# Blocks of a graph layer worked off inside the gather pass, in ascending order of their steps

## The chip, the cores and the metric

The kernel runs on one core of one Trainium2 chip. The metric is the device time of one execution in microseconds (us). Five engines run their own instruction streams and wait for one another on semaphores: PE (TensorE, matmuls), DVE (VectorE), ACT (ScalarE), POOL (GpSimd) and SP (SyncE, which here only starts transfers).

## The reference

The input is a table of 6250 rows of 256 numbers and a list of 106,250 edges, sorted by the row they point to (`dst`). Two layers follow. Layer 0 is a two-step graph attention network and a slice-attention block, both with residuals. Layer 1, which the change is about, is two graph isomorphism (GIN) convolutions on the feature-normed table, then a dense row layer:

```python
def _gin_conv(x, src, dst, n, W1, b1, gamma, beta, W2, b2):
    agg = jax.ops.segment_sum(x[src], dst, num_segments=n)
    h = x + agg
    h = jax.nn.relu(_batchnorm(h @ W1 + b1, gamma, beta))
    return jax.nn.relu(h @ W2 + b2)
```

The batch norm needs the mean and variance of every column of `h @ W1 + b1` over all 6250 rows, so the second half of a convolution can start only when the first half is done for every row. All numbers are fp32.

## The kernel before

The rows stand in 49 blocks of 128 (the last has 106 rows). `core.arena` in SBUF holds the table by block (`NB * D` columns from the start, a block's own 256 columns) and, from column `AGG0` on, each block's sum over its edges (`ACW` columns each).

`plan_steps` cuts the sorted edges into tiles of 128. A *step* is one tile in one block: a tile that straddles a border is taken once for each block it touches. That gives some 880 steps, in the order of the blocks; `step_idx` holds the 128 source rows of each step, `step_dst` the place within its block to which each edge goes, `step_same` is 1 where a step belongs to the block of the step before (0 starts a new sum), and `step_at` is the arena column of the block's sum. `plan_steps` works in SBUF and PSUM with short chains of DVE operations, each with a `drain` behind it, and matmuls that spread results over partitions.

`edge_pass` runs over the steps in 110 groups of `GS = 8`. It is called four times: `e1` and `e2` for the attention layers (`attend=True`, much more work for each step), `e3` and `e4` for the two GIN convolutions (`attend=False`). In `e3` and `e4`:

- ACT copies the group's row numbers into a ring of four (`idx_ring`, L1082), three groups ahead.
- POOL starts one indirect transfer for each step (L842): 128 rows of 1 KB from the table in HBM into a ring of four groups (`work`). It waits at the first step of a group until PE has used up the group four before (`sums_done[GS - 1]`).
- DVE makes the group's 0/1 selection matrices with one comparison of 128x1024 numbers (`select`, L864).
- PE multiplies selection and gathered rows (L1044, one sum of 128x256 per step, in three banks of PSUM), once all rows of the group have landed.
- DVE adds that sum to the block's place in the arena (L904), one addition for each step, in order, each waiting for the one before. The columns are read from `step_at` into registers, a group at a time (L887).

Then `gin_layer` runs, in two program blocks. The first half goes over pairs of blocks: DVE adds table and sum (L1750), PE turns the result (L1776), ACT copies it out of PSUM (L1803), PE multiplies by `w_a` (L1788), ACT adds the bias and writes the hidden rows over the sums' part of the arena (L1809), DVE takes `bn_stats` of them (L1757). At the end come `bn_aggr` (L1763) and the addition of epsilon (L1765), and only then scale and shift are known. The second half: ACT takes scale, shift and relu (L1854), PE multiplies by `w_b` (L1910), DVE adds the bias (L1880), ACT takes relu (L1861), and SP stores the rows (`n1`) or loads the rows of the residual `x2_rows` (`n2`, L1838), each load after `r_set` of its pair.

The loops are written with `unrolled`: some slots at the head and the tail written out, and a hardware loop of a few slots between them. Within a slot each engine has its part of several groups or blocks, with an offset.

Of the kernel before, what the change touches and what calls it, by code (L numbers as in the profile page):

```python
# [6 lines left out]
F32 = mybir.dt.float32  # L7
BF16 = mybir.dt.bfloat16
I32 = mybir.dt.int32
# [5 lines left out]
D = 256  # L15
# [26 lines left out]
DEEP = 7  # L42
ARENA = 25700
# [36 lines left out]
class Core:  # L80


    def __init__(self, nc, stack):
        self.nc, self.stack = nc, stack
        self.arena = self.sb("arena", [P, ARENA])
        self.work = self.sb("work", [P, RING * GS * ROW1])
# [11 lines left out]
        self.step_at = self.sb("step_at", [1, SK], I32)  # L98
        self.er = self.sb("er", [P, H1, NB])
# [5 lines left out]
        self.idx_ring = self.sb("idx_ring", [P, RING, GS], I32)  # L105
        self.psum = stack.enter_context(nc.psum_tensor("psum", [P, 4096], F32))
# [50 lines left out]
def plan_steps(nc, core, src, dst):  # L157
# [16 lines left out]
    below = scratch(NB)  # L174
    bound, bound_i = scratch(1), scratch(1, I32)
# [10 lines left out]
    with ExitStack() as st:  # L186
# [27 lines left out]
        def _(dve):  # L214
            nc.vector.memset(below[:, 0:1], 0.0)
            dve.wait_ge(edges_in, 32)
# [17 lines left out]
        @block.tensor  # L234
        def _(pe):
            pe.wait_ge(counted, 1)
            nc.tensor.matmul(core.bank(0, 1)[0:NB, :], below[0:EP, 0:NB], core.ones[0:EP, 0:1], start=True, stop=True)

            nc.tensor.matmul(core.bank(3, 1)[0:1, :], disorder[0:EP, :], core.ones[0:EP, 0:1], start=True, stop=True)


    with ExitStack() as st:
        reached_set, brow_summed = sems(nc, st, "reached_set brow_summed")
# [3 lines left out]
        def _(dve):  # L247
            nc.vector.tensor_copy(bound_i[0:NB, :], core.bank(0, 1)[0:NB, :])
            nc.vector.tensor_scalar(core.unordered[:], core.bank(3, 1)[0:1, :], 1.0, None, ALU.min)
            dve.drain()  # L250
            nc.vector.tensor_single_scalar(tile_i[0:NB, 0:1], bound_i[0:NB, :], P.bit_length() - 1, ALU.arith_shift_right)
            dve.drain()
            nc.vector.tensor_copy(blk_off[0:NB, 0:1], tile_i[0:NB, 0:1])
            dve.drain()
            nc.vector.tensor_tensor(bound[0:NB, :], blk_off[0:NB, 0:1], core.part[0:NB, :], ALU.add)
            dve.drain()
            nc.vector.tensor_scalar(reached[0:NB, :], k_idx[0:NB, :], bound[0:NB, 0:1], None, ALU.is_ge)\
                .then_inc(reached_set, 1)
            dve.wait_ge(brow_summed, 1)
            nc.vector.tensor_scalar(brow, core.psum[:, 512:512 + 2 * 512].rearrange("p (a k) -> p a k", a=2)  # L260
                                    [:, :, 0:SK // 2], -1.0, None, ALU.add)
            dve.drain()
            nc.vector.tensor_tensor(trow, k_idx, brow, ALU.subtract)
# [8 lines left out]
        @block.tensor  # L272
        def _(pe):
            pe.wait_ge(reached_set, 1)
# [1429 lines left out]
def gin_layer(nc, core, name, wa, ba, gamma, beta, wb, bb, table=None, x2_rows=None):  # L1704
# [4 lines left out]
    w_a = core.hot[:, 0, 0:2 * D].rearrange("p (k n) -> p k n", k=2)  # L1709
    w_b = core.hot[:, 0, 2 * D:4 * D].rearrange("p (k n) -> p k n", k=2)  # L1710
    vecs = core.hot[:, 1, 0:6].rearrange("p (v k) -> p v k", v=3)
    bias = core.hot[:, 1, 8:8 + D]
    agg = core.hot[:, 1, 300:304].rearrange("p (k n) -> p k n", k=2)
    scale, shift, std = (core.hot[:, 1, 304 + 2 * n:306 + 2 * n] for n in range(3))
    stats = core.hot[:, 2, 0:2 * PAIRS * 6].rearrange("p (k q n) -> p k q n", k=2, q=PAIRS)
    u = core.work[:, 0:4 * D].rearrange("p (r n) -> p r n", r=4)

    ut = core.work[:, 4 * D:8 * D].rearrange("p (r k n) -> p r k n", r=2, k=2)
    rt = core.work[:, 8 * D:12 * D].rearrange("p (r k n) -> p r k n", r=2, k=2)

    def hidden(q, k, n=None):

        return core.arena[:, cols(q, 2 * D, AGG0 + k * blocks(q) * P, n or blocks(q) * P)]

    def width(q):
        return TAIL if isinstance(q, int) and q == PAIRS - 1 else D
# [3 lines left out]

    with ExitStack() as st:
        weights_in, u_set, u_turned, ut_copied, product, hid_set, stats_set = sems(
            nc, st, " ".join(f"{name}_{n}" for n in "weights_in u_set u_turned ut_copied product hid_set stats_set".split()))
        block = st.enter_context(nc.Block())

        @block.sync
        def _(sp):
            for t, a in ((w_a, wa.rearrange("(k p) n -> p k n", p=P)), (w_b, wb.rearrange("(k p) n -> p k n", p=P)),
                         (vecs[:, 0], ba), (vecs[:, 1], gamma),
                         (vecs[:, 2], beta), (bias, bb.partition_broadcast(P))):  # L1740
                sp.dma_start(t, a).then_inc(weights_in, 16)

        @block.vector
        def _(dve):
            def slot(s, c, t):
                if in_range(s, 0, PAIRS):

                    ge(dve, u_turned, 2 * (s - 1))
                    for i in range(blocks(s)):
                        nc.vector.tensor_tensor(u[:, 2 * c + i], core.arena[:, cols(s, 2 * D, i * D, D)],  # L1750
# [11 lines left out]
            for k in range(2):  # L1762
                nc.vector.bn_aggr(agg[:, k], stats[:, k])  # L1763
# [246 lines left out]
```

## Time and profile before

| | us |
|---|---|
| median of 3 runs | 5860.35 (5856.4 to 5873.81) |
| span of the profiled execution | 7506.3 |
| passes `e1`, `e2` in it, first gather to last | 1867.1, 1685.6 |
| passes `e3`, `e4` in it, first gather to last | 1313.2, 1311.5 |
| first halves of `gin_layer` in it | 70.3, 71.4 |

Nothing but its span is on record of the profiled execution's own time. It is 1646 us longer than the median of the runs, which had no profiler. Durations are read from it, and a comparison with the runs has to say where those 1646 us lie. Times stand from the start of the span; "busy" leaves out register, branch, semaphore and DMA-issuing instructions, and an indirect transfer of POOL is its instruction, not the movement of the data.

### The profile page before, as it was taken

The page shows a single profiled execution, that of the slowest core. Times are in us where ns is not written, and L with a number is a line of the kernel's source. Part 1 is how long each engine was busy: PE and PEld are TensorE (multiplying, and loading weights), DVE is VectorE, ACT ScalarE, POOL GpSimd, SP SyncE. Part 2 cuts the span into 40 slices and gives each one's busy share as a digit, 9 for nine tenths or more (in the row PEclk, how much of TensorE's full clock was granted, in tenths as well). Part 3 has the DMA queues.
Part 4 walks back from the last instruction along what each step waited for, and adds up shares of the span by engine and source line. Part 5 has one row for each costly group of instructions (what it writes and reads, how often), then busy time and mean ns, then how long its engine had stood idle before and what let it go on. Part 6 is the DMA issues. An engine that isn't in the chain of part 4 may idle for free. (4 is left out here: it accounts for less than half of the span.)

```text
span 7506.3 us, 86034 instructions
## 1 busy us (share of the span) xinstructions
PE 4150.2 (55%) x18333; PEld 2761.1 (37%) x18333; DVE 3876.8 (52%) x10890; ACT 2164.0 (29%) x6875; POOL 3679.3 (49%) x3694
## 2 busy tenths in 40 slices
PE   2555555555564555555555974555555755555558
PEld 1344444444443333333332462222222522222236
DVE  5555555655564555555556763444434444344346
ACT  0455555555533334333432220000000400000004
POOL 1344444444415445444442206666766166666651
PEclk8666677777786777777777986766666866677679
DMA  2222222222213333333332033333333133332222
GB/s 68 84 76 75 78 77 78 78 78 78 78 60 92 84 84 85 85 86 85 85 86 73 6 105 87 86 87 86 90 89 87 62 87 89 87 87 86 86 74 71
DMA packets 285595, 601.88 MB, mean 80 GB/s; under 512 B 70343, under 2 KB 143621, under 8 KB 285526
## 3 DMA queue, kind: packets, MB, share of 16 engines
q0 software_dynamic: 169408, 465.22, 22.9%
q1 hardware_dynamic: 106038, 126.74, 5.3%
q10 hardware_dynamic: 10080, 9.18, 0.4%
q8 instruction: 22, 0.36, 0.0%
q14 instruction: 47, 0.39, 0.0%
HBM read 554.68 MB, written 46.19 MB: 80 GB/s over the span
## 5 line engine op out<-in xcount | busy, mean ns | idle before, releaser
L842 POOL DMA_INDIRECT work<-rows_gat,idx_ring x1760 | 1748.3, 993 | 2089.1 <-ACT arena L1116 1298.9
L842 POOL DMA_INDIRECT work<-rows_gin,idx_ring x1760 | 1771.8, 1007 | 1227.2 <-issue 1012.9
L1044 PE MATMUL psum<-work,hot 128*128 128x256 f32 x3520 | 1400.9, 518 | 1295.5 <-issue 836.3
L1044 PE MATMUL psum<-arena,hot 128*128 128x258 f32 (+1 forms) x3520 | 1284.6, 501 | 1369.2 <-DVE arena L904 1270.7
L904 DVE SCALAR_TENSOR_TENSOR arena<-arena,step_same,psum 128x256 f32 x1760 | 845.1, 480 | 1575.3 <-remote 544.8
L1044 PEld LDWEIGHTS psum<-work,hot 128*128 128x128 f32 x3520 | 730.1, 240 | 1966.3 <-issue 1419.2
L1044 PEld LDWEIGHTS psum<-arena,hot 128*128 128x128 f32 x3520 | 779.9, 246 | 1677.9 <-DVE arena L904 845.3
L904 DVE SCALAR_TENSOR_TENSOR arena<-arena,psum 128x129 f32 (+1 forms) x2640 | 955.5, 390 | 845.9 <-remote 610.7
L1093 ACT ACTIVATE arena<-hot,arena 128x128 f32<-128x128 f32 x2640 | 793.3, 387 | 412.6 <-issue 382.0
L1116 ACT ACTIVATE arena<-work,arena 128x129 f32<-128x129 f32 (+1 forms) x2640 | 891.9, 425 | 11.1
L1082 ACT COPY idx_ring<-step_idx 128x8 int32 (+1 forms) x444 | 84.7, 193 | 2597.3 <-DMA work<-rows_gin,idx_ring 2494.5
L1029 PE MATMUL psum<-ident,arena 128*128 128x128 f32 x2640 | 611.1, 420 | 291.4 <-DVE arena L918 218.4
L1029 PEld LDWEIGHTS psum<-ident,arena 128*128 128x128 f32 x2640 | 548.5, 227 | 404.4 <-issue 291.5
L864 DVE TENSOR_TENSOR hot<-iota_col,step_dst 128x1024 f32<-128x1024 f32 x440 | 537.2, 1222 | 8.2 <-PEq L1619 5.4
L918 DVE TENSOR_REDUCE arena<-psum 128x8 f32<-128x1024 f32 (+1 forms) x440 | 399.6, 950 | 6.0 <-PE psum L1029 3.7
L987 DVE TENSOR_TENSOR arena<-work,psum 128x16 f32<-128x16 f32 (+1 forms) x220 | 36.2, 165 | 698.5 <-remote 688.0
L1110 ACT ACTIVATE arena<-arena 128x16 f32<-128x16 f32 (+1 forms) x220 | 46.7, 212 | 839.7 <-DVE arena L1005 829.4
L1127 ACT ACTIVATE arena<-arena 128x16 f32<-128x16 f32 (+1 forms) x220 | 44.9, 204 | 572.2 <-DVE arena L983 552.8
L1067 PEld LDWEIGHTS psum<-arena 128*128 128x128 bf16 x5280 | 158.3, 96 | 94.7 <-issue 58.3
L1067 PE MATMUL psum<-arena 128*128 128x4 bf16 (+1 forms) x5280 | 166.1, 164 | 35.1 <-issue 29.2
L512 PE MATMUL psum<-hot,work 128*128 128x260 f32 (+2 forms) x588 | 154.8, 388 | 0.0
L1352 POOL TENSOR_TENSOR work<-work 128x512 f32<-128x512 f32 (+1 forms) x49 | 64.2, 1311 | 144.5 <-DVE work L1322 144.5
(236 smaller groups left out, 3301.3 us busy)
## 6 DMA issues: line engine op xcount, KB each, us to landing
arena<-dl_rows SPq DMA_DIRECT2D x220, 256.0 KB
work<-rows_gat,idx_ring POOLq DMA_INDIRECT x1760
work<-rows_gin,idx_ring POOLq DMA_INDIRECT x1760
rows_gat<-work SPq DMA_DIRECT2D x49, 130.0 KB, 1.8
rows_gat<-work SPq DMA_DIRECT2D x49, 129.0 KB, 2.1
x_rows<-arena ACTq DMA_DIRECT2D x49, 128.0 KB, 2.2
work<-x_rows SPq DMA_DIRECT2D x49, 128.0 KB, 2.1
x_rows<-arena SPq DMA_DIRECT2D x49, 128.0 KB, 1.9
```

The lines of the kernel that those rows point to most:

```text
L512: last = nc.tensor.matmul(core.bank(4 + r, width), turned[:, r, k], weights[k], start=(k == 0), stop=(k == 1))
L842: nc.gpsimd.indirect_dma_start(ring[:, c, j], None, table, bass.IndirectOffsetOnAxis(ap=idx_ring[:, c, j:j + 1], axis=0)).then_inc(rows_in ...
L864: nc.vector.tensor_tensor(pick[:, q], core.iota_col[:].unsqueeze(1).to_broadcast([P, GS, P]), core.step_dst[:, cols(g, GS)].unsqueeze(2).t ...
L904: nc.vector.scalar_tensor_tensor(own, own, keep, sums(j)[:, h * unit:(h + 1) * unit], ALU.mult, ALU.add).then_inc(added[j], 1)
L918: nc.vector.tensor_reduce(top.rearrange("p j h -> p (j h)")[:, a * (G4 // 2):(a + 1) * (G4 // 2)], turned[:, (c - 1) % TURNED].rearrange(" ...
L1029: last = nc.tensor.transpose(turned[:, c % TURNED, n * P:(n + 1) * P], masked[:, j, h], core.ident[:])
L1044: nc.tensor.matmul(sums(j), pick[:, (c - 2) % RING, j], rhs, start=True, stop=True)\
L1067: last = nc.tensor.matmul(at_edge[:, j], pick_t[:, (c + 1) % 2, j], known[:, (c + 1) % 2, i, j], start=(i == 0), stop=(i == 2))
L1082: nc.scalar.copy(idx_ring[:, q], core.step_idx[:, cols(g, GS)]).then_inc(idx_set, 1)
L1093: last = nc.scalar.activation(masked[:, j, h], pick[:, q, j], ACT.Copy, scale=lift[:, q, j, h:h + 1])
L1116: last = nc.scalar.activation(weighted[:, r, j, h * unit:(h + 1) * unit], ring[:, (c - 2) % RING, j, h * unit:(h + 1) * unit], ACT.Copy, s ...
L1352: nc.gpsimd.tensor_tensor(total[0:rows], total[0:rows], sw[0:rows, c % 2], ALU.add).then_inc(totalled, 1)
```

## The change

The steps stand in another order: `plan_steps` sorts the 49 blocks by the number of their steps, smallest first, with the last block (the short one) always last. The rank of each block comes from a comparison of all keys with one another, by a few matmuls and comparisons; `order_at` keeps the arena columns of the block at each place of the order. All four passes take the steps in this order.

`e3` and `e4` are now made by a new function, `gin_edges`, in 98 groups of `GE = 9` steps (49 turns of 18, 882 steps). Since the average block has no more than 18 steps and the smallest come first, the block at place b is complete after turn b at the latest. So each turn of two groups also takes one block through the first half: DVE adds table and sum, PE turns it, ACT copies, PE multiplies by `w_a`, ACT adds the bias and writes the hidden rows over the block's own table rows, DVE takes two `bn_stats` of 128 columns. The offsets between these steps are 3, 4, 4, 5, 5 and 7 groups after the first group of the block's turn. The selection matrices have a ring of two instead of four and are made one group ahead. The weights, the bias and the small vectors are loaded at the start of the pass into places that the attention layers no longer need (`GinPlaces`, views of `er_parts` and `er_steps`).

`gin_layer` keeps only its second half, reads the hidden rows from their new place, and its loads of `x2_rows` no longer wait for `r_set`.

```diff
@@ constants
+GE = 9
+NGE = 2 * NB
+RGE = 4
+assert NGE * GE >= E // P + NB
@@ plan_steps, second block, DVE
+            nc.vector.tensor_scalar(smaller[0:NB, :], core.bank(4, NB)[0:NB, :], key[0:NB, 0:1], 0.0, ALU.is_lt, ALU.add,
+                                    accum_out=rank[0:NB, :])
...
+            nc.vector.tensor_scalar(core.order_at[:, :, 0:1].rearrange("o b n -> o (b n)"), core.bank(7, NB)[0:1, :], float(D), None,
+                                    ALU.mult)
@@ plan_steps, second block, PE
+            nc.tensor.matmul(core.bank(4, NB)[0:NB, :], core.ones[0:NB, 0:NB], key_diag[0:NB, :], start=True, stop=True)\
+                .then_inc(keys_wide, 1)
...
+            nc.tensor.matmul(core.bank(5, 2)[0:NB, :], smaller[0:NB, :], block_tile[0:NB, :], start=True, stop=False)
+            nc.tensor.matmul(core.bank(5, 2)[0:NB, :], takes_prev[0:NB, :], shrink[0:NB, :], start=False, stop=True)
+            nc.tensor.matmul(core.bank(6, 1)[0:NB, :], later[0:NB, :], size[0:NB, :], start=True, stop=True)
+            nc.tensor.matmul(core.bank(7, NB)[0:1, :], core.part[0:NB, 0:1], takes[0:NB, :], start=True, stop=True)\
+                .then_inc(ranked, 1)
...
-                last = nc.tensor.matmul(core.bank(1 + a, SK // 2), core.ones[0:NB, :],
-                                        reached[0:NB, a * (SK // 2):(a + 1) * (SK // 2)], start=True, stop=True)
+                half = reached[0:NB, a * (SK // 2):(a + 1) * (SK // 2)]
+                nc.tensor.matmul(core.bank(1 + a, SK // 2), block_wide[0:NB, :], half, start=True, stop=True)
+                last = nc.tensor.matmul(core.bank(4 + a, SK // 2)[0:1, :], steps_by[0:NB, 1:2], half, start=True, stop=True)
@@ the new function
+def gin_edges(nc, core, name, table, wa, ba, gamma, beta, wb, bb):
...
+        def _(pool):
+            def slot(s, c, t):
+                pool.wait_ge(idx_set, s + 1)
+                ge(pool, sums_done[GE - 1], s - RGE + 1)
+                pool.nop(nofuse=True)
+                for j in range(GE):
+                    nc.gpsimd.indirect_dma_start(
+                        ring[:, c, j], None, table,
+                        bass.IndirectOffsetOnAxis(ap=idx_ring[:, c, j:j + 1], axis=0)).then_inc(rows_in[c], 16)
+            unrolled(pool, NGE, RGE, slot, 4, 2)
...
+            def select(g, q):
+                ge(dve, sums_done[GE - 1], g - 1)
+                nc.vector.tensor_tensor(
+                    pick[:, q], core.iota_col[:].unsqueeze(1).to_broadcast([P, GE, P]),
+                    core.step_dst[:, cols(g, GE)].unsqueeze(2).to_broadcast([P, GE, P]), ALU.is_equal)\
+                    .then_inc(pick_set, 1)
+            def slot(s, c, t):
+                if in_range(s, 0, NGE - 1):
+                    select(s + 1, (c + 1) % 2)
+                if in_range(s, 0, NGE):
+                    same = core.step_same[:, cols(s, GE)]
+                    at = nc.values_load_multi_w_load_instructions(
+                        core.step_at[0:1, cols(s, GE)], engines=[mybir.EngineType.DVE], min_val=AGG0, max_val=ARENA - ACW,
...
+                    for j in range(GE):
+                        dve.wait_ge(sums_done[j], s + 1)
+                        ge(dve, added[(j - 1) % GE], s + 1 if j else s)
+                        own = core.arena[:, 0:ARENA][:, bass.ds(at[j], D)]
+                        nc.vector.scalar_tensor_tensor(own, own, same[:, j:j + 1], sums(j), ALU.mult, ALU.add)\
+                            .then_inc(added[j], 1)
+                if c % 2 == 0:
+                    return
+                if in_range(s, 3, 2 * NB + 3):
+                    b = place(s, t, c, 3)
...
+                        own_at, agg_at = nc.values_load_multi_w_load_instructions(
+                            core.order_at[0:1, bass.ds(b, 1), :].rearrange("o b n -> o (b n)"),
...
+                    ge(dve, added[GE - 1], min(s, NGE - 1) + 1 if isinstance(s, int) else s + 1)
+                    ge(dve, u_turned, b - 1)
+                    nc.vector.tensor_tensor(here.u[:, (c - 3) // 2 % 2], own, agg, ALU.add).then_inc(u_set, 1)
+                if in_range(s, 7, 2 * NB + 7):
+                    b = place(s, t, c, 7)
...
+                    dve.wait_ge(hid_set, b + 1)
+                    dve.nop(nofuse=True)
+                    for k in range(2):
+                        nc.vector.bn_stats(here.stats[:, k, bass.ds(b, 1)].rearrange("p o n -> p (o n)"),
+                                           hidden[:, k * P:k * P + n])
+            select(0, 0)
+            unrolled(dve, SLOTS, RGE, slot, 8, SLOTS - NGE + 2)
...
+        def _(pe):
+            def slot(s, c, t):
+                if in_range(s, 0, NGE):
+                    pe.wait_ge(pick_set, s + 1)
+                    pe.wait_ge(rows_in[c], (t + 1) * 16 * GE)
+                    for j in range(GE):
+                        ge(pe, added[(j - 3) % GE], s + 1 if j >= 3 else s)
+                        nc.tensor.matmul(sums(j), pick[:, c % 2, j], ring[:, c, j], start=True, stop=True)\
+                            .then_inc(sums_done[j], 1)
+                if c % 2 == 0 and in_range(s, 4, 2 * NB + 4):
+                    b = place(s, t, c, 4)
+                    pe.wait_ge(u_set, b + 1)
+                    ge(pe, ut_copied, b)
+                    for k in range(2):
+                        last = nc.tensor.transpose(core.bank(0, D)[:, k * P:(k + 1) * P],
+                                                   here.u[:, (c - 4) // 2 % 2, k * P:(k + 1) * P], core.ident[:])
+                    last.then_inc(u_turned, 1)
+                if c % 2 == 1 and in_range(s, 5, 2 * NB + 5):
+                    b = place(s, t, c, 5)
...
+                    pe.wait_ge(ut_copied, b + 1)
+                    ge(pe, hid_set, b)
+                    for m in range(2):
+                        for k in range(2):
+                            last = nc.tensor.matmul(core.bank(1, D)[:, m * P:(m + 1) * P], here.w_a[:, k, m * P:(m + 1) * P],
+                                                    here.ut[:, (c - 5) // 2 % 2, k], start=(k == 0), stop=(k == 1))
+                    last.then_inc(product, 1)
+            unrolled(pe, SLOTS, RGE, slot, 8, SLOTS - NGE + 2)
...
+            def slot(s, c, t):
+                if in_range(s, 0, NGE - 3):
+                    ge(act, rows_in[(c + 3) % RGE], turn(t, c, -3, RGE) * 16 * GE)
+                    stage(s + 3, (c + 3) % RGE)
+                if c % 2 == 0 and in_range(s, 4, 2 * NB + 4):
+                    b = place(s, t, c, 4)
+                    act.wait_ge(u_turned, b + 1)
+                    ge(act, product, b - 1)
+                    nc.scalar.activation(here.ut[:, (c - 4) // 2 % 2].rearrange("p k n -> p (k n)"), core.bank(0, D), ACT.Copy)\
+                        .then_inc(ut_copied, 1)
+                if c % 2 == 1 and in_range(s, 5, 2 * NB + 5):
+                    b = place(s, t, c, 5)
...
+                    act.wait_ge(product, b + 1)
+                    act.nop(nofuse=True)
+                    for m in range(2):
+                        last = nc.scalar.activation(hidden[:, m * P:(m + 1) * P], core.bank(1, D)[:, m * P:(m + 1) * P],
+                                                    ACT.Identity, bias=here.vecs[:, 0, m:m + 1])
+                    last.then_inc(hid_set, 1)
+            for g in range(3):
+                stage(g, g)
+            act.wait_ge(weights_in, 96)
+            unrolled(act, SLOTS, RGE, slot, 8, SLOTS - NGE + 2)
@@ gin_layer
+    def hidden(q, k, n):
+        return core.arena[:, cols(q, 2 * D, 0, n * D)].rearrange("p (b k e) -> p b k e", b=n, k=2)[:, :, k]
...
-                    sp.wait_ge(r_set, q + 1)
...
+                        act.nop(nofuse=True)
```

## Rows read from the trace of the kernel before

**Rows 1.** Page, part 5, the four passes' gathers.

```profile
L842 POOL DMA_INDIRECT work<-rows_gat,idx_ring x1760 | 1748.3, 993 | 2089.1 <-ACT arena L1116 1298.9
L842 POOL DMA_INDIRECT work<-rows_gin,idx_ring x1760 | 1771.8, 1007 | 1227.2 <-issue 1012.9
```

**Rows 2.** Windows: e1, e2, e3, first half, second half, e4, its end, first half.

```profile
core 0: us, PE busy (x) PEld busy (x) DVE busy (x) ACT busy (x) POOL busy (x), PEclk, DMA share, GB/s
...
245.10:2112.20 1867.10, 1022.60 (x5988) 804.55 (x5988) 1085.86 (x3826) 1081.23 (x3761) 911.13 (x880) 0.69 0.29 78
...
2254.70:3940.30 1685.60, 870.25 (x5126) 625.95 (x5126) 874.44 (x2878) 659.14 (x2041) 837.12 (x880) 0.74 0.33 86
...
4507.00:5820.20 1313.20, 694.04 (x1727) 361.55 (x1728) 531.60 (x971) 21.10 (x107) 884.57 (x880) 0.68 0.31 88
...
5833.20:5903.50 70.30, 59.59 (x298) 46.67 (x298) 37.44 (x103) 33.85 (x75) 0.00 (x0) 0.95 0.04 10
5903.50:5964.90 61.40, 49.11 (x196) 37.54 (x196) 23.15 (x55) 44.55 (x104) 0.04 (x1) 0.92 0.31 105
5964.90:7276.40 1311.50, 682.58 (x1722) 354.97 (x1722) 529.86 (x967) 21.11 (x107) 887.18 (x880) 0.69 0.30 88
...
7295.10:7366.50 71.40, 60.34 (x298) 48.01 (x298) 37.41 (x102) 34.08 (x75) 0.00 (x0) 0.93 0.03 9
```

**Rows 3.** Timeline of POOL in e3, two gathers in a row.

```profile
5814.14 0.95 POOL L842 DMA_INDIRECT work<-rows_gin,idx_ring  x1 [0.30 <-issue]
5815.39 0.95 POOL L842 DMA_INDIRECT work<-rows_gin,idx_ring  x1 [0.30 <-issue]
```

**Rows 4.** Timeline of DVE in e3: late additions, additions at their pace, a selection.

```profile
5801.82 0.48 DVE L904 SCALAR_TENSOR_TENSOR arena<-arena,step_same,psum 128x256 f32 x1 [3.73 <-issue]
5806.02 0.48 DVE L904 SCALAR_TENSOR_TENSOR arena<-arena,step_same,psum 128x256 f32 x1 [3.72 <-DMA arena<-dst_rows]
5806.74 0.48 DVE L904 SCALAR_TENSOR_TENSOR arena<-arena,step_same,psum 128x256 f32 x1 [0.24 <-remote]
...
5815.24 0.48 DVE L904 SCALAR_TENSOR_TENSOR arena<-arena,step_same,psum 128x256 f32 x1 [0.20 <-DVE arena L904]
5815.64 1.22 DVE L864 TENSOR_TENSOR hot<-iota_col,step_dst 128x1024 f32<-128x1024 f32 x1
```

**Rows 5.** Timeline of the end of the first half behind e3, all engines.

```profile
5896.89 0.41 DVE L1750 TENSOR_TENSOR work<-arena 128x256 f32<-128x256 f32 x1
...
5897.44 0.41 PE L1776 MATMUL psum<-ident,work 128*128 128x128 f32 x2
...
5898.24 0.38 ACT L1803 ACTIVATE work<-psum 128x256 f32<-128x256 f32 x1
...
5899.62 1.52 ACT L1809 ACTIVATE arena<-psum,hot 128x256 f32<-128x256 f32 x4 [0.99 <-PE psum L1788]
5900.49 1.12 DVE L1757 BATCH_NORM_STATS2 hot<-arena 128x6 f32<-128x256 f32 x4 [1.35 <-ACT arena L1809]
5901.64 1.52 DVE L1763 BATCH_NORM_AGGREGATE hot<-hot 128x2 f32<-128x150 f32 x2
5903.25 0.17 DVE L1765 TENSOR_SCALAR hot<-hot 128x2 f32<-128x2 f32 x1
```

**Rows 6.** Source line of the register loads, 4507.0 to 5833.2 (ns min/median/max).

```profile
L887 DVEq TENSOR_LOAD <-step_at x109: 594/598/612, 4533.3 to 5827.2; - x109
```

**Rows 7.** Groups of plan_steps' second block, 66 to 80 us.

```profile
L276 PE MATMUL psum<-arena,ones 49*128 49x448 f32 x4 | 3.4, 991 | 2.0 <-DVE arena L257 2.0
...
L251 DVE TENSOR_SCALAR arena<-arena 49x1 int32<-49x1 int32 x1 | 0.1, 146 | 0.1
```

**Rows 8.** Timeline of e3, a selection and the gather beside it.

```profile
5002.46 1.22 DVE L864 TENSOR_TENSOR hot<-iota_col,step_dst 128x1024 f32<-128x1024 f32 x1
5002.55 1.95 POOL L842 DMA_INDIRECT work<-rows_gin,idx_ring  x1 [0.31 <-issue]
```

More of the change, by code:

```diff
@@ L215, in _ @@
             nc.vector.memset(below[:, 0:1], 0.0)
+            nc.vector.memset(below[:, NB:NB + 1], float(EC))
+            nc.vector.tensor_scalar(place_key[0:NB, :], core.part[0:NB, :], float(NB - 1), float(1 << 20), ALU.is_ge, ALU.mult)
+            dve.drain()
+            nc.vector.tensor_tensor(place_key[0:NB, :], place_key[0:NB, :], core.part[0:NB, :], ALU.add)
             dve.wait_ge(edges_in, 32)
@@ L1701, in _ @@
             unrolled(pe, CHUNKS, 2, add_squares, 2, 1)
-def gin_layer(nc, core, name, wa, ba, gamma, beta, wb, bb, table=None, x2_rows=None):
-    PAIRS = -(-NB // 2)
[L1709 to L1726, printed above, removed]
-    def blocks(q):
-        return 1 if isinstance(q, int) and q == PAIRS - 1 else 2
-    with ExitStack() as st:
-        weights_in, u_set, u_turned, ut_copied, product, hid_set, stats_set = sems(
-            nc, st, " ".join(f"{name}_{n}" for n in "weights_in u_set u_turned ut_copied product hid_set stats_set".split()))
@@ L1737, in _ @@
         def _(sp):
[L1738 to L1740 removed]
+            for t, a in ((here.w_a, wa.rearrange("(k p) n -> p k n", p=P)), (here.w_b, wb.rearrange("(k p) n -> p k n", p=P)),
+                         (here.vecs[:, 0], ba), (here.vecs[:, 1], gamma),
+                         (here.vecs[:, 2], beta), (here.bias, bb.partition_broadcast(P))):
@@ L1812, in _, with stage @@
-            unrolled(act, PAIRS + 1, 2, slot, 2, 3)
+            def stage(g, q):
+                nc.scalar.copy(idx_ring[:, q], core.step_idx[:, cols(g, GE)]).then_inc(idx_set, 1)
+            def slot(s, c, t):
[10 more added lines that the diff above has]
+                    b = place(s, t, c, 5)
+                    if isinstance(s, int) and b == LAST:
+                        hidden = core.arena[:, LAST * D:NB * D]
+                    else:
+                        own_at, = nc.values_load_multi_w_load_instructions(
+                            core.order_at[0:1, bass.ds(b, 1), 0:1].rearrange("o b n -> o (b n)"),
+                            engines=[mybir.EngineType.Activation], min_val=0, max_val=(NB - 1) * D,
+                            skip_runtime_bounds_check_because="a place in the order is one of NB blocks")[1]
+                        hidden = core.arena[:, bass.ds(own_at, D)]
+                    act.wait_ge(product, b + 1)
[4 more added lines that the diff above has]
+                    last.then_inc(hid_set, 1)
@@ new lines, in _, with gin_layer, blocks @@
+            for g in range(3):
+                stage(g, g)
+            act.wait_ge(weights_in, 96)
+            unrolled(act, SLOTS, RGE, slot, 8, SLOTS - NGE + 2)
+def gin_layer(nc, core, name, table=None, x2_rows=None):
+    PAIRS = -(-NB // 2)
+    here = GinPlaces(core)
+    w_b, vecs, bias, agg, scale, shift, std = (here.w_b, here.vecs, here.bias, here.agg, here.scale, here.shift, here.std)
+    rt = core.work[:, 8 * D:12 * D].rearrange("p (r k n) -> p r k n", r=2, k=2)
+    def hidden(q, k, n):
+        return core.arena[:, cols(q, 2 * D, 0, n * D)].rearrange("p (b k e) -> p b k e", b=n, k=2)[:, :, k]
+    def blocks(q):
+        return 1 if isinstance(q, int) and q == PAIRS - 1 else 2
```

174 lines of the change are left out of this document (111 added, 63 removed).

## Prediction

> **What bounds the kernel now.** I read the page's costliest groups first: the two lines of indirect transfers are the longest, 3520 of them with about 1.0 us of POOL each [rows 1]. So the four passes come first, and the windows cut the span into them [rows 2]. They show that POOL is busy for two thirds of `e3` and `e4`, PE and DVE for about half, and that POOL rests in the first half of `gin_layer` behind each pass. What POOL does when nothing holds it is in the timeline: one gather begins every 1.25 us, 0.95 busy and 0.30 between [rows 3]. 880 of them would take 1103 us; the pass takes 1313.2.
>
> The difference has two parts. 884.6 us of busy time is 49 more than 880 x 0.95: some gathers are longer. What is left of the window behind busy time and 880 gaps of 0.30 is 1313.2 - 884.6 - 264 = 164.6 us, in which POOL waits for a free place in the ring. The same sum gives 160.3 us for `e4`, 692.0 for `e1` and 584.5 for `e2` [rows 2]. The cause is seen on DVE: additions follow one another after 0.20 to 0.24 us of rest when things go well, and in stretches after 3.7 us, one after the other [rows 4].
>
> These waits are 1601 us together, and the profiled execution is 1646 us above the median of the runs. I conclude that the runs have hardly any of them, and that without the profiler all four passes go at POOL's pace: 7506.3 - 1601.4 is 5905, within 0.8% of 5860.35. I sum changes in the profile's durations without these waits and set them against the median.
>
> At that pace two groups before the change hold POOL for 2 x (8 x 1.25 + 0.45) = 20.9 us (the 0.45 is 49 us of long gathers over 110 groups). DVE needs 16 x 0.70 for additions and 2 x 1.22 for selections [rows 4], 13.6 us. It is free for 7.3 us of every 20.9, PE and ACT for longer.
>
> **The change, part by part.**
>
> *Removed: both first halves.* 70.3 + 71.4 = 141.7 us [rows 2], at whose end nothing else runs.
>
> *Their work goes under the gathers.* POOL hides it. Per two groups DVE now has 18 x 0.70 + 2 x 1.37 (the selection grows from 1024 to 1152 numbers) + 0.41 for table plus sum + two `bn_stats` of 128 columns at 0.28 [rows 5] + two register loads at 0.60 [rows 6] + some 0.4 of waits: 17.9 us, against 2 x (9 x 1.25 + 0.57) = 23.6 of POOL. 5.7 us are left. PE's two transposes and its product take about 1.5 us per two groups and ACT's copy and bias about 1.1, both well inside. So I cost it at nothing. If the cover were gone, each us that DVE exceeds POOL by costs 49 us a pass.
>
> The added waits are in order of time. DVE's `bn_stats` of block b stands two groups behind the ACT write that it waits for, and the additions queued behind it belong to rows already landed. ACT's bias write waits for PE in its slot, and behind it stands the copy of row numbers for a group that POOL reaches about three groups later. PE's product waits for an ACT copy made a group before. None should show.
>
> *Left over at the end.* The last two blocks can only go through after the last addition. The last single block before took from 5896.89 to 5903.42, 6.5 us [rows 5]. The block ahead of it adds one round from copy to bias write, 5898.24 to 5901.14, 2.9 us. A register load adds 0.6, and `bn_aggr` over 294 instead of 150 numbers something between 0 and 1.5, of which I take 0.5: it is a short instruction, nearer to its fixed cost. That is 10.5 us a layer, +21.0.
>
> *More steps.* 882 gathers for 880, twice: 4 x 1.25 = +5.0. The last group has nine additions for eight, 2 x 0.70 = +1.4.
>
> *The plan.* Ten more short DVE steps with their drains: 0.15 busy each [rows 7], 0.22 with the drain, 2.2 us. PE's spread over the steps doubles from four passes of 3.4 us in all [rows 7] to eight, +3.4. Five small matmuls and two crossings between the engines, about 2.4. Sum +8, between 5 and 12. It lies on the path: everything waits for the plan.
>
> *Selections against gathers.* A gather that begins while the selection runs is held: 1.95 us in place of 0.95 beside a selection of 1.22 [rows 8]. Over the pass that was 0.45 us a group. The loss goes with the square of the selection's length if phases are mixed: 0.45 x (1.37/1.22)^2 = 0.57, by 98 groups 56 us against 49. I take +6 a pass, +12. The ends are a selection that never meets a gather's start, -49 a pass (`e2`'s 837.1 us of busy time is that case [rows 2]), and one that always meets it at the worst moment, 98 x 1.37 = 134, +85 a pass. I take the mixed value because the groups of `e3` and `e4` as profiled give it.
>
> The addition of table and sum also reads two SBUF operands, and the trace of the pass does not show it beside a gather. Its bounds are 0 and 49 x 0.41 = 20 us a pass. By chance alone it meets a start with 0.41/1.25 and then holds it for half its length: 0.07 x 49 = 3.4 us, +7 for both.
>
> On these two terms the Trainium skill (SBUF — State Buffer, Who interferes with whom) says that a `tensor_tensor` with both inputs in SBUF takes only the read side of the port pair that VectorE shares with GpSimd, and infers that the writing of descriptors is not held by it. By that rule both terms would be nothing and the sum 19 us lower, about 5756. The held gather of 1.95 us speaks against it here.
>
> *Second half.* Hidden rows are read from another place at the same size. An added no-op on ACT for each block costs 0 to 0.1 us; 98 x 0.025 = +2.5. The loads of `x2_rows` start earlier, but DVE was not waiting for them: nothing. `e1` and `e2` do the same number of steps in another order: nothing.
>
> **Sum.** -141.7 + 21.0 + 5.0 + 1.4 + 8 + 12 + 7 + 2.5 = -84.8 us. 5860.35 - 84.8 = 5775 us.
>
> **Rivals.**
>
> *Late additions decide (slower).* DVE's cover falls from 7.3 to 5.7 us for two groups. In the profiled `e3` two groups took 1313.2/55 = 23.9 us against 13.6 of DVE's own work, so lateness there was about 10 us. If the runs carry part of it, the part up to 7.3 is hidden today. From 5.7 on it shows, at 98 us per us for both passes; the gain is used up at 5.7 + 85/98 = 6.6. At 7.3 the price is 157 - 85 = +72, 5932 us. For it: the stretches of 3.7 us exist [rows 4]. Against: the window between 6.6 and 7.3 is small. Chance 0.06.
>
> *Selections fall on gathers.* The selection now stands ahead of a group's additions, and in every second slot behind the block's work; its phase against POOL is set anew. At the worst moment always, and the block addition too, it costs 85 x 2 - 12 + 33 = 191 us more than I took, 5966 us; the gain is used up when each group loses 0.43 us more. Halfway is 5870. For it: gathers of 1.95 us occur [rows 8]. Against: the mean over 110 groups is far below that. Chance 0.10. The Trainium skill (the same page and section) has a lock that whoever comes first holds for a whole instruction, which would price it so.
>
> *Selections miss the gathers.* 49 + 6 a pass less, 5775 - 110 = 5665 us. For it: `e2` [rows 2]. Chance 0.08.
>
> *Nothing is hidden.* If the block's chain holds DVE at each second slot for the 1.43 us that a block took before (70.3/49) and longer, the pass grows by what the first half lost: 5860 us. Against: 5.7 us of cover. Chance 0.04.
>
> *My forecast:* 0.72.
>
> **The numbers.** Around 5775 the collisions alone move the time by some 50 us either way, the tail and the plan by 8. I give 5705 to 5845, which leaves out most of the miss case and the upper half of the two slow ones. Less than 0.3% (18 us) could not be told from no change. Faster by more: nearly all of my forecast, the miss case and half of the collision case, 0.84. Same: 0.07. Slower: 0.09.
>
> **What would show it.** In the new profile: no stretch without gathers between a pass's last addition and the second half beyond some 11 us; 882 gathers at 1.25 us where POOL isn't held; DVE's `bn_stats` and block additions between the additions, with no idle time before them that ends on ACT; the plan's second block about 8 us longer. Ring waits will be there again under the profiler, perhaps more of them, so the profiled span may fall by less than the runs. I am wrong if POOL's busy time per gather rises well above 1.01 us, or if the runs show lateness that the profile lets me ascribe to the profiler.

## The result, and the profile after

The changed kernel takes 5847.01 us (5837.89 to 5855.22, twelve runs), the kernel before 5864.85 us beside it (twelve runs): a ratio of 0.9969, 95% interval 0.9959 to 0.9979. The gain is 18 us. The prediction said 85, and its range ended at 5845. The profiled execution took 5846.38 us, its span 5844.5. One execution of the kernel before, of 21 beside the first experiments, took 9626.57 us where the others took 5858.52 to 5872.58; it is left out of the ratios, and what stretched it is not known, since no trace of it was kept.

The profiled execution of before was stretched by late additions [rows 2, 4]; that of after is not. So the kernel before was profiled once more as it stands (5861.53 us, ratio 0.9997, 0.9987 to 1.0007; span 5855.4); below, "before" is that profile.

> The kernel before once more, for a profile that no late completion stretches. Theory A (selections now fall on gathers): its third and fourth pass take 1105 to 1125 us from first to last gather, with at most 20 us of gather time above 0.95 us per gather, against 1169 us and 65 us after. Theory B (a pass is as long in both, the time went elsewhere): both passes at about 1165 us, and the 100 us are missing in the stretches between the passes.

The passes came out at 1126 us with 22 us of gather time above 0.95 us each: a little beyond theory A's figures, and far from theory B's 1165.

The four passes in windows, each from its first gather's start to its last one's end, columns as in [rows 2]; first the kernel before:

```profile
244.30:1403.40 1159.10, 785.58 (x6000) 581.39 (x6000) 1068.42 (x3843) 1067.17 (x3771) 867.79 (x880) 0.94 0.47 126
1540.10:2677.40 1137.30, 778.45 (x5166) 510.12 (x5167) 875.86 (x2901) 652.26 (x2050) 869.50 (x880) 0.88 0.48 128
3236.60:4362.90 1126.30, 702.11 (x1744) 520.84 (x1744) 542.26 (x981) 21.11 (x107) 858.44 (x880) 0.69 0.36 102
4506.20:5632.40 1126.20, 700.34 (x1744) 519.93 (x1744) 542.55 (x981) 21.11 (x107) 858.31 (x880) 0.69 0.36 102
```

and the kernel after:

```profile
252.50:1422.40 1169.90, 804.18 (x5999) 599.44 (x6000) 1073.21 (x3843) 1068.38 (x3771) 880.85 (x880) 0.92 0.46 125
1562.10:2698.20 1136.10, 756.55 (x5159) 492.27 (x5160) 877.41 (x2901) 652.30 (x2050) 868.12 (x880) 0.91 0.49 128
3259.20:4429.00 1169.80, 680.55 (x2208) 505.22 (x2208) 585.59 (x1107) 56.53 (x235) 901.23 (x882) 0.77 0.35 99
4511.90:5681.80 1169.90, 678.84 (x2208) 507.04 (x2208) 588.36 (x1108) 56.52 (x235) 901.38 (x882) 0.77 0.35 99
```

Read them as a budget. From the end of `e3` to the start of `e4` were 143.3 us, now 82.9; from the end of `e4` to the end of the span 223.0, now 162.7. That is -120.7 for the two first halves. `e1` starts 8.2 later. `e3` and `e4` are 43.5 and 43.7 longer: +87.2. `e1` and `e2` add 10.8 and -1.2, the stretches behind them 4.8 together. The sum is -10.9, and by that the two spans differ; the medians of the runs differ by 18.

So the hidden work was hidden, and three quarters of the gain was given back inside the two passes that hide it. What is longer there is POOL's own busy time, not its waits. Waits of POOL for 3265 to 4425 us of after (engine, what it waited for, total, times, longest):

```profile
POOL work L1830 <- issue: 253.3, 831, 0.3
POOL work L1830 <- PE psum L1911: 12.2, 40, 0.3
```

These are the 0.30 us between one gather and the next, and nothing else. The page's groups of after, for [rows 1]:

```profile
L1830 POOL DMA_INDIRECT work<-rows_gin,gin_idx x1764 | 1802.6, 1022 | 849.8 <-issue 739.8
...
L1841 DVE TENSOR_TENSOR hot<-iota_col,step_dst 128x1152 f32<-128x1152 f32 x196 | 264.5, 1350 | 20.0 <-issue 11.9
```

A gather that nothing holds takes 0.947 us here (the mean with selections out of the way, below). By that `e3`'s gathers were held 858.44 - 880 x 0.947 = 25 us, 0.23 a group, and are now held 901.23 - 882 x 0.947 = 66 us, 0.67 a group. 82 of the 87 us are this, for both passes; four gathers more are the other 5.

The timeline shows how, for [rows 8]. In before, two turns:

```profile
3850.59 1.22 DVE L864 TENSOR_TENSOR hot<-iota_col,step_dst 128x1024 f32<-128x1024 f32 x1
3880.36 1.22 DVE L864 TENSOR_TENSOR hot<-iota_col,step_dst 128x1024 f32<-128x1024 f32 x1
...
3851.50 1.13 POOL L842 DMA_INDIRECT work<-rows_gin,idx_ring  x1 [0.30 <-issue]
3880.63 1.77 POOL L842 DMA_INDIRECT work<-rows_gin,idx_ring  x1 [0.30 <-issue]
```

and in after:

```profile
3605.30 1.36 DVE L1841 TENSOR_TENSOR hot<-iota_col,step_dst 128x1152 f32<-128x1152 f32 x1 [0.28 <-issue]
3605.41 2.06 POOL L1830 DMA_INDIRECT work<-rows_gin,gin_idx  x1 [0.30 <-issue]
```

Each held gather of `e3` and `e4` ends 0.81 to 0.83 us after the selection's end, here 3851.81 and 3852.63, 3881.58 and 3882.40, 3606.66 and 3607.47. A gather well under way when a selection starts is not lengthened by it; the next one loses what is left of the selection when it begins, less some 0.13 us (0.947 - 0.82). So the loss follows from where in the gathers' 1.25 us a selection starts. In `e3` of before 67 of 108 selections start 0.2 to 0.4 us behind a gather and cost the next one some 0.1 to 0.2 us; in after 59 of 96 start 0.5 us behind or later, and the 33 at 1.0 to 1.3 us cost 1.0 to 1.1 each.

The end of a pass in after, DVE, for [rows 5]: the last addition, the last rows' `bn_stats`, the two aggregates, the end of the first half.

```profile
4440.30 0.48 DVE L1859 SCALAR_TENSOR_TENSOR arena<-arena,step_same,psum 128x256 f32 x1 [0.20 <-DVE arena L1859]
...
4446.75 0.44 DVE L1892 BATCH_NORM_STATS2 er_steps<-arena 128x6 f32<-128x106 f32 x2 [1.64 <-ACT arena L1966]
4447.27 2.82 DVE L1898 BATCH_NORM_AGGREGATE er_steps<-er_steps 128x2 f32<-128x294 f32 x2
4450.17 0.17 DVE L1900 TENSOR_SCALAR er_steps<-er_steps 128x2 f32<-128x2 f32 x1
```

### The profile page after: what moved, and what is told of

Same layout as the page of the kernel before. It is cut to its first block and busy times, and to the rows that moved or that the text cites. A ratio compares the mean times of both kernels' runs of the same rounds, so it can differ in the third digit from the quotient of the medians.

```text
span 5844.5 us, 87770 instructions
## 1 busy us (share of the span) xinstructions
PE 3680.1 (63%) x18741; PEld 2628.5 (45%) x18741; DVE 3894.2 (67%) x10988; ACT 2146.4 (37%) x6996; POOL 3711.0 (63%) x3698
## 5 line engine op out<-in xcount | busy, mean ns | idle before, releaser
L1830 POOL DMA_INDIRECT work<-rows_gin,gin_idx x1764 | 1802.6, 1022 | 849.8 <-issue 739.8
L1911 PE MATMUL psum<-work,hot 128*128 128x256 f32 x3528 | 1270.4, 526 | 1030.0 <-DMA work<-rows_gin,gin_idx 743.1
L1911 PEld LDWEIGHTS psum<-work,hot 128*128 128x128 f32 x3528 | 899.4, 269 | 1366.2 <-issue 754.7
L1100 PE MATMUL psum<-arena,hot 128*128 128x258 f32 (+1 forms) x3520 | 1068.0, 432 | 293.0 <-DVE arena L960 235.9
L1100 PEld LDWEIGHTS psum<-arena,hot 128*128 128x128 f32 x3520 | 650.1, 207 | 576.8 <-DVE arena L960 353.0
L1085 PE MATMUL psum<-ident,arena 128*128 128x128 f32 x2640 | 445.5, 316 | 392.7 <-DVE arena L974 252.3
L1085 PEld LDWEIGHTS psum<-ident,arena 128*128 128x128 f32 x2640 | 338.8, 161 | 529.1 <-issue 308.0
L1966 ACT ACTIVATE arena<-psum,er_steps 128x128 f32 (+1 forms) x196 | 61.4, 364 | 1271.9 <-PE psum L1931 1271.9
L1841 DVE TENSOR_TENSOR hot<-iota_col,step_dst 128x1152 f32<-128x1152 f32 x196 | 264.5, 1350 | 20.0 <-issue 11.9
L920 DVE TENSOR_TENSOR hot<-iota_col,step_dst 128x1024 f32<-128x1024 f32 x220 | 269.5, 1225 | 0.2
```

Source lines behind the costliest of these rows:

```text
L920: nc.vector.tensor_tensor(pick[:, q], core.iota_col[:].unsqueeze(1).to_broadcast([P, GS, P]), core.step_dst[:, cols(g, GS)].unsqueeze(2).t ...
L1085: last = nc.tensor.transpose(turned[:, c % TURNED, n * P:(n + 1) * P], masked[:, j, h], core.ident[:])
L1100: nc.tensor.matmul(sums(j), pick[:, (c - 2) % RING, j], rhs, start=True, stop=True)\
L1830: nc.gpsimd.indirect_dma_start(ring[:, c, j], None, table, bass.IndirectOffsetOnAxis(ap=idx_ring[:, c, j:j + 1], axis=0)).then_inc(rows_in ...
L1911: nc.tensor.matmul(sums(j), pick[:, c % 2, j], ring[:, c, j], start=True, stop=True)\
```

## The experiments

Theory A: selections hold more gathers than before. Theory B: the passes are longer, or the time is lost, for another reason. Each ratio is to the kernel before, run beside the experiment; its medians beside the four groups of experiments were 5863.73, 5853.95, 5864.43 and 5874.93 us, so experiments from different groups are compared by their ratios.

**One operand out of SBUF, after.** In `gin_edges`:

```diff
-                    pick[:, q], core.iota_col[:].unsqueeze(1).to_broadcast([P, GE, P]),
+                    pick[:, q], core.bank(2, P).unsqueeze(1).to_broadcast([P, GE, P]),
...
+            nc.vector.tensor_copy(core.bank(2, P), core.iota_col[:])
+            dve.drain()
             select(0, 0)
```

> The changed kernel; the column of places that a selection compares with is copied to a free PSUM bank at the start of the two graph layers' passes, so that a selection has one operand in SBUF instead of two; the work is the same. Theory A: the gathers beside selections fall from about 2.0 to about 0.95 us, the third and fourth pass from 1169 to 1105 to 1112 us, the time from 5847 to about 5725 to 5745 us. Theory B: within 10 us of 5847, the passes stay at 1169 us.

5712.73 us, ratio 0.9741 (0.9727 to 0.9755). From this kernel's page and its windows over `e3` and `e4`:

```profile
L1830 POOL DMA_INDIRECT work<-rows_gin,gin_idx x1764 | 1670.7, 947 | 848.7 <-issue 752.6
```

```profile
3258.70:4362.50 1103.80, 681.65 (x2208) 515.61 (x2208) 586.05 (x1107) 56.44 (x235) 835.45 (x882) 0.77 0.37 105
4446.40:5550.00 1103.60, 675.58 (x2208) 499.81 (x2208) 586.93 (x1108) 56.45 (x235) 835.25 (x882) 0.79 0.37 105
```

The selections take as long as before (1.35 us) at the same places, and the 66 us a pass are gone. The gain is 12 us more than theory A's best figure. Theory A holds: it is the second SBUF operand. The block additions are still there and show their price:

```profile
3606.57 0.43 DVE L1877 TENSOR_TENSOR er_steps<-arena 128x256 f32 x1 [0.44 <-DVE arena L1859]
3606.66 1.15 POOL L1830 DMA_INDIRECT work<-rows_gin,gin_idx  x1 [0.30 <-issue]
```

0.2 us for that gather, but few starts are met: under 3 us a pass.

**The same in the kernel before**, in its `e3` and `e4` alone.

> The kernel before with the same edit in its third and fourth pass: places compared with are read from PSUM. Theory A says that these passes hold few gathers already, so it gains 10 to 40 us on 5865 and stays over 5820. If selections held gathers in the kernel before as much as after (theory B's form), it gains about 120 us, to 5745.

5807.50 us, ratio 0.9911 (0.9897 to 0.9925): 56 us, more than theory A's 10 to 40. Its passes are 27 us shorter each, here `e3`:

```profile
3241.00:4340.20 1099.20, 652.10 (x1744) 479.79 (x1744) 542.32 (x981) 21.11 (x107) 831.49 (x880) 0.74 0.37 105
```

So it loses some 0.25 us a group in the runs too, not only in the profile. This kernel and the one before it, run side by side, are 95 us apart (5807.50 to 5712.73): that is what the change is worth where selections hold nothing. Left without its two terms for held gathers, the forecast's sum is 104.

**The order of the steps alone**: `plan_steps` of after, everything else of before.

> The kernel before with the order of the steps alone changed (the plan that sorts blocks ascending); graph layers' passes in groups of six and first halves behind the passes, as before. Theory A: 5 to 15 us slower than before, the plan's cost and two more steps per pass. Theory B in its form that the order of the steps lengthens the passes: 50 to 100 us slower, with the passes of the profile at 1165 us.

5875.49 us, ratio 1.0022 (1.0012 to 1.0031), 12 us slower. Its `e3` and `e4` take 1126.5 and 1126.1 us, as before, in groups of eight with 880 steps (not the groups of six and the two more steps that the expectation has). The order lengthens neither.

**PSUM in all four passes**, the fastest version. `e1` and `e2` get a place in bank 4.

> The changed kernel with the places that selections compare with read from PSUM in all four passes. Theory A (a selection with two SBUF operands holds the gather that it meets, in every pass): the first two passes, whose gathers are 44 and 42 us above 0.947 us each, lose 60 to 80 us on top of the graph layers' gain, 5635 to 5655 us. Rival: the attention passes are paced by ScalarE's weighting rather than by held gathers, less than 20 us more, over 5690 us.

5666.66 us, ratio 0.9681 (0.9668 to 0.9694). That lies between the two figures, and each theory was right for one pass. `e2` goes from 1136.1 to 1103.6 us; `e1` only to 1158.3, though its gathers too are held no longer (832.51 us for 880). Windows of `e1` and `e2`, and POOL's waits in `e1`:

```profile
251.40:1409.70 1158.30, 790.09 (x5992) 586.17 (x5992) 1072.37 (x3842) 1065.72 (x3767) 832.51 (x880) 0.93 0.45 126
1544.70:2648.30 1103.60, 759.32 (x5157) 482.98 (x5157) 881.76 (x2900) 652.23 (x2050) 835.84 (x880) 0.91 0.47 131
```

```profile
POOL work L899 <- issue: 267.4, 834, 0.6
POOL work L899 <- ACT arena L1175: 56.7, 40, 2.3
```

DVE and ACT are busy 1072 and 1066 us of `e1`'s 1158: there another limit stood close behind the held gathers; the waits on ACT fit the rival.

**A selection in two instructions**, of five and four steps, both operands in SBUF:

```diff
+                for n, (j0, j1) in enumerate(((0, 5), (5, GE))):
+                    one = nc.vector.tensor_tensor(
+                        pick[:, q, j0:j1], ...
```

> The changed kernel with each selection of nine steps made in two instructions, of five and of four steps. If a held gather waits for the end of the one instruction that it meets, a gather waits for the rest of a piece: with starts spread over the gathers' 1.25 us, some 0.37 us a turn in place of 0.65, 29 us a pass, 5785 to 5800 us. If a gather only shares the port and loses in proportion to the time beside a selection, two pieces cost as much as one: 5840 to 5855 us.

5762.51 us, ratio 0.9839 (0.9826 to 0.9853), passes of 1131.0 and 1135.3 us, gathers held 27 and 32 us (862.61 and 866.93 us of POOL for 835.25), a little better than expected. The first piece and the gather that begins beside it:

```profile
3658.51 0.81 DVE L1842 TENSOR_TENSOR hot<-iota_col,step_dst 128x640 f32<-128x640 f32 x1
3658.59 1.54 POOL L1830 DMA_INDIRECT work<-rows_gin,gin_idx  x1 [0.30 <-issue]
```

The gather ends 0.81 us after the first piece, though the second piece runs to 3659.92. So it is for 101 of the 121 gathers of `e3` and `e4` that begin beside a first piece; ten wait for the second piece as well. The same elements in two pieces hold less than half as much: a gather mostly waits for the one instruction that it meets, and slips in between two.

**Why after meets more.** First the block work, put behind the passes with groups of nine kept:

> The changed kernel with the first halves' block work taken out of the passes and run behind them; the groups of nine and the order of the steps stay. Theory A1 (the block work in every second turn displaces the selections): the third and fourth pass fall from 1169 to 1115 to 1130 us. Theory A2 (the groups of nine, with their selection made one turn ahead, do it by themselves): the passes stay at 1155 to 1170 us. In both the two halves behind the passes come back with 60 to 75 us each; the time is 5860 to 5890 by A1 and 5940 to 5985 by A2.

6144.08 us, ratio 1.0482 (1.0456 to 1.0508). Its passes:

```profile
3244.60:4420.80 1176.20, 645.83 (x1746) 457.51 (x1746) 544.31 (x970) 18.90 (x95) 907.76 (x882) 0.76 0.33 99
4655.60:5827.60 1172.00, 651.12 (x1746) 463.45 (x1746) 545.54 (x971) 18.90 (x95) 903.52 (x882) 0.74 0.34 99
```

A2, with passes a little above its figures: the groups of nine do it without the block work (held 72 and 68 us). The total missed both figures: with this loop of blocks the stretch between the two passes is 234.8 us in place of 82.9. Then the lead of the selections, a ring of four instead of two:

> The changed kernel with four places for selections in place of two, and each selection made one turn further ahead, so that TensorE does not wait for one (it did so 22 times, 79.7 us, in the third pass). If late selections are what spreads their starts over the gathers' 1.25 us, starts come back to some 0.3 us behind a gather's and a turn loses 0.35 to 0.42 us in place of 0.66: passes of 1140 to 1146 us, 5790 to 5805 us. If the spread comes from elsewhere: 5835 to 5855 us.

5829.72 us, ratio 0.9964 (0.9952 to 0.9976), as the changed kernel; passes 1169.0 and 1166.8. It isn't the lead. The waits that I had put down to late selections are still there (22, 81.8 us in `e3`), so a longer lead does not end them; what does is left open.

**Moving the start.** The kernel before with a copy from PSUM to PSUM added ahead of each selection of `e3` and `e4`, 0.56 us, then with two longer ones:

```diff
+                        for n, width in enumerate((384,)):
+                            ge(dve, pad_done[n], s)
+                            nc.vector.tensor_copy(core.bank(2 + n, width), core.bank(0, width)).then_inc(pad_done[n], 1)
                         select(s + 1, (c + 1) % RING, turn(t, c, -1, RING))
```

> The kernel before with one copy of 384 columns from PSUM to PSUM added ahead of each selection of its third and fourth pass: some 0.5 us more of VectorE a turn, where VectorE is idle for over 2.5 us a turn. It moves a selection's start from some 0.3 to some 0.8 us behind a gather's. Theory A (the start decides what a gather loses): a turn loses 0.50 to 0.60 us in place of 0.24, passes of 1150 to 1165 us in place of 1125, 5910 to 5945 us. Rival (idle time of VectorE costs nothing, the length of the pass has another cause): within 10 us of the kernel before.

> The same with two copies of 512 columns, some 1.25 us a turn, which is one whole step of the gathers. Theory A: the selection meets the next gather at the same point, so the passes stay within 10 us of 1125 and the time within 20 us of the kernel before, though VectorE does more than twice the added work of the shorter delay. Rival (added work on VectorE lengthens the pass): more than the shorter delay, over 5945 us.

5867.17 us (1.0003, 0.9993 to 1.0012) and 5871.82 us (1.0012, 1.0003 to 1.0022). The second is as theory A says (passes of 1126.1 and 1131.8 us). The first came out at the rival's figure and refutes theory A in its simple form. Windows of the shorter delay:

```profile
3247.50:4376.10 1128.60, 657.41 (x1744) 494.43 (x1744) 593.79 (x1091) 21.11 (x107) 860.73 (x880) 0.69 0.35 102
4517.40:5647.80 1130.40, 648.63 (x1744) 478.29 (x1744) 594.43 (x1091) 21.11 (x107) 862.57 (x880) 0.73 0.35 102
```

The starts didn't move to 0.8 us. In `e3` they settled in two places in turn, mostly 0.6 and 0.2 us behind a gather; the two kinds of turn lose 0.41 and 0.11 on average, 0.26 together, about as before. The same delay with the places in PSUM was the control:

> The kernel before with the shorter delay and the selections' places read from PSUM in the third and fourth pass. Theory A: with one operand in SBUF a selection holds nothing wherever it starts, so passes of 1098 to 1102 us and the 5808 us of the kernel with PSUM alone, within 10. Rival (the delay itself costs): 30 us or more above it.

5811.34 us (0.9906, 0.9889 to 0.9923), passes of 1099.6 and 1099.2 us: as expected. So all that the passes of the shorter delay take beyond these is held gathers, and the rival's other cause is not there. And in groups of nine with the blocks behind, where starts are late:

> The kernel with the block work behind the passes and groups of nine, with the same copy of 384 columns ahead of each selection of the third and fourth pass. There selections start some 0.8 us behind a gather's start; half a us later most of them begin just behind the next one. Theory A: a turn loses 0.3 to 0.45 us in place of 0.74, passes of 1130 to 1148 us in place of 1173, so that added work makes the kernel 50 to 85 us faster, 6060 to 6095 us. Rival: 6144 us or more.

6135.10 us (1.0436, 1.0390 to 1.0481), passes 1155.0 and 1163.6. In the one profile of each kernel the added work shortens the passes by 21 and 8 us; the expected 25 to 43 was too much. In the runs the gain is not clear of noise: the ratios are 1.0482 and 1.0436, and their intervals overlap.

**Selections ahead of the ninth addition**, without and with block work in the pass:

```diff
                     for j in range(GE):
+                        if j == GE - 1 and in_range(s, 0, NGE - 2):
+                            select(s + 2, (c + 2) % RGE)
                         dve.wait_ge(sums_done[j], s + 1)
```

> The kernel with the block work behind the passes, its selections put ahead of each group's ninth addition instead of behind it (in a ring of four). The first addition of a turn stands 0.4 us behind a gather's start, the selection then 0.72 us earlier than before, some 0.1 us behind one. Theory A (the ninth addition ahead of the selection moves it to where it holds): a turn loses 0.05 to 0.25 us in place of 0.74, passes of 1110 to 1128 us in place of 1173, 6035 to 6060 us. Rival (the length of nine steps and the selection's size do it wherever it stands): passes over 1150 us, over 6100 us.

> The changed kernel with the same edit: selections ahead of the ninth addition, and so ahead of the block work of every second turn too. Theory A: passes of 1112 to 1135 us in place of 1169, 5735 to 5785 us. Rival: 5830 to 5855 us.

6104.06 us (1.0374, 1.0329 to 1.0420) and 5829.61 us (0.9922, 0.9906 to 0.9939). Passes fall by 18 to 24 us to 1152.3 and 1154.4, and by 13 to 17 us to 1153.2 and 1157.0: a fifth to a third of what is held. The runs follow: 1.0374 against 1.0482, and 0.9922 against the changed kernel's 0.9969. The passes of both are beyond theory A's figures, and the times are at the rival's. The ninth addition has a part in it, not the greater one; with block work the starts drift through the whole 1.25 us.

So the collision is shown, its size per turn is shown for each arrangement, and where a selection starts does matter. What stays open is why starts settle where they do: the next group's gathers are themselves displaced by each collision, so the start answers back to any shift. That is argued, not shown.

## Why the prediction was wrong, step by step

*First halves removed, left over at the end:* -120.7 forecast, and the stretches behind `e3` and `e4` are 120.7 shorter. The size was right; that it agrees to the tenth is luck. The last blocks ran from the last addition to the end in 9.6 us (4440.78 to 4450.34) for 10.5, though the aggregates within it cost 1.3 us more than before [rows 5], not 0.5. The last addition, in turn, ends 11.8 us behind the last gather of `e3`, for 10.2 before.

*Hidden work costs nothing:* right. POOL's waits show none of it, and with selections in PSUM a pass of 882 gathers takes 1103.8 us.

*More steps and one more addition:* 6.4 forecast; the four gathers are 5 of it, and the later last addition, some 1.6 us a layer for 0.7, lies in the stretches above.

*The plan:* +8; `e1` starts 8.2 later.

*Block additions against gathers:* +7 forecast, under 6 measured: with selections out of the way a pass is held under 3 us.

*No-op, second half:* +2.5 forecast. The second half behind `e3` took 61.6 us (4450.34 to 4511.90) for 61.4 before [rows 2]: nothing.

*`e1` and `e2`:* nothing forecast, +9.6 in the profile, and 4.8 in the stretches behind them. The order of the steps alone leaves `e1` at 1159.8 us. In the other profiles `e1` takes 1159 to 1167 us where it is as before, and 1162 to 1169 us where it is as after, so much of this can be scatter; the rest is left open.

*Selections against gathers:* this is the step that failed. It took 0.45 us a group before and 0.57 after, +12 together. Measured are 0.23 and 0.67, and +82 (block additions, under 6, among it). Of the 35 us a pass between 41 measured and 6 forecast, some 24 come from the value before, (0.45 - 0.23) x 110, and some 10 from the value after, (0.67 - 0.57) x 98. The 0.45 came from a stretched execution, in whose `e3` selections start anywhere between two gathers; an undisturbed pass loses half that. The law with the square of the selection's length holds for mixed starts: by the rule above, starts spread evenly over 1.25 us would lose about 0.48 and 0.60 us (an estimate). What failed is the premise that starts are mixed in both kernels. In before they are not, two thirds of them stand where a meeting is cheap; in after they lie over the whole 1.25 us, a third of them where it is dearest. At equal starts the longer selection costs some 0.1 us a group more (starts at 0.2 to 0.3 us lose 0.20 for 0.10), 10 of the 41 us a pass. The other 31 are other starts. The sign of being wrong that I gave, well above 1.01 us of POOL a gather, hardly shows it: 1.022 after, because the 1.01 was itself too high (0.975 in the undisturbed `e3` before).

The rival *selections fall on gathers* named it, with 0.10 as its chance and a break-even of 0.43 us more a group. Measured are 41 us a pass for the 6 forecast, 0.36 a group more: short of the break-even, so the kernel is still faster, but beyond the range. The range's upper end lay 70 us over the forecast, where the rival's worst case, 85 us a pass and the block additions, gave 191.

The passage of the Trainium skill (SBUF — State Buffer, Who interferes with whom) that I weighed has two sides here. That a VectorE instruction with at most one input in SBUF, outside its two-port modes, leaves GpSimd alone agrees with the 0.947 us of the gathers once places are in PSUM. That two SBUF inputs hold an instruction of GpSimd that reads SBUF fits the held gathers, if a gather's reading of its row numbers is what waits, which no run here tells. I took its inference that descriptor writing isn't held by such a `tensor_tensor` to mean that these gathers pass. The 2.06 us gather shows that they are held; it doesn't show whether the inference is wrong, since the reading may be what waits.

*Late additions:* expected again under the profiler. Neither profile above has them, and both profiled executions (5857.26 and 5846.38 us) take no longer than the others, so the profiler by itself does not bring them, though I had concluded that it does. What stretched the one profile by 1646 us is left open. The pace of 1.25 us that I took for the runs was right.

## What to carry to other kernels

When an engine paced by a steady stream is held by another's instructions, price it from an undisturbed execution, by where in the stream's period they start, and keep the worst meeting in the range. Before regrouping work, take the collision out: one operand moved to PSUM gave the changed kernel 134 us here, against the 18 of the regrouping by itself; without collisions the regrouping is worth 95. A shift that is meant to dodge such a collision may be answered by the loop itself, so time it, don't count on it.

## What the runs showed that I had not expected

A held gather of `e3` or `e4` ends 0.81 to 0.83 us after the selection does, while the selection keeps its own 1.22 or 1.35 us wherever it starts: the loss is all on POOL's side. An added 0.56 us of VectorE in each turn left one kernel's passes the same, and in the one profile of another they were 21 and 8 us shorter. And a copy of 128 columns into a free PSUM bank, once a pass, removes 66 us from it.
